# Graph attention and experts on one core: experts' addresses worked out together, one block, the rows' second normalisation at another place, the output bias by a product with ones

## The chip, the cores and the metric

The kernel runs on one core of a Trainium2 chip. The metric is the device time of one execution in microseconds (us). The kernel before took 873.25 us (median of three runs, 872.61 to 873.3).

TensorE (PE) multiplies, VectorE (DVE) and ScalarE (ACT) work on tiles of 128 partitions, GpSimd (POOL) does small elementwise work and issues indirect DMAs, and SyncE (SP) issues the other DMAs. Each engine works through its own list of instructions in order; between engines only semaphores make one wait for another.

## The reference

`x` holds 64 graphs of 128 nodes with 128 features, and `adj` an adjacency matrix for each graph. Cut to what matters:

```python
h0 = graph_mha(n, adj > 0, Wq0, bq0, Wk0, bk0, Wv0, bv0)      # n = layernorm(x); 4 heads of 32
x1 = concat(n, h0)
h1 = graph_mha(x1, adj > 0, Wq1, bq1, Wk1, bk1, Wv1, bv1)
x = x + relu(concat(x1, h1) @ Wout + bout)

m = layernorm(x)                                              # the second normalisation
idx = top_k(m @ Wg + bg, 2)                                   # two of 8 experts for each node
h = gelu(m @ W1[e] + b1[e])                                   # 128 -> 256
x = x + sum over the two chosen experts of (h @ W2[e] + b2[e])
```

There are 8192 rows (nodes). All inputs are float32, and the products are made of float16 or bfloat16 high and low parts, three products for one.

## The kernel before

**Stage 1, the graph part.** The graphs are taken two at a time: 32 units. The program is a list of steps; at step i each engine does a fixed list of jobs, each for the unit that is as many steps behind as the table says. `ORDER`, `ACT_ORDER`, `DVE_ORDER`, `POOL_ORDER` and `SP_ORDER` are these tables (L34 to L44): `("gate", 4)` at step i works on unit i - 4. So a number is a lag, and the place in the table is the place in the engine's own list. The jobs in `PAIRED` run once for two units, a group of four graphs, 16 groups in all. The jobs `root2`, `high2`, `low2` and `ranks` fall on even steps, `gate`, `slots` and `scatter` on odd ones.

**From a group to its slots.** When `output` and `residual` (DVE, L813) have made the new rows of a group, these jobs follow:

- `root2`, POOL (L500): 1/sqrt(variance) and the shift of every row.
- `high2`, ACT (L674): four activations write the normalised rows `xn2` (L680), one more their float16 high part (L684).
- `low2`, POOL (L521): the low part, `pay<-xn,pay` (L525). SP then turns both parts by four DMA transposes into `x2T` (L379).
- `gate`, PE (L1040), then `choose`, DVE (L846): the gate's products, the two best experts, a code for the pair.
- `ranks`, PE and ACT (L1057, L691), and `book`, POOL (L528 to L564): counts for each of the 28 pairs of experts, and from them the place of every row. `book` is a chain of some 20 small instructions.
- `slots`, DVE (L874), and `scatter`, POOL (L566): four indirect DMAs write the rows, their numbers and their code into the buffer `slots` in device memory, sorted by pair of experts in 91 tiles of 128 rows.

PE has `gate` after `scores0` and before `ranks`, `sums1` and `qkv1` in its list; DVE has `slots` and `gate` (`choose`) before the row maxima of `scores0`, which ACT's exponentials (L661) wait for.

The bias of the output product is added by DVE: `og<-bX,bout_bc` (L816) adds it and frees the bank of PSUM, and L825 takes the maximum with zero and adds the old rows.

**Stage 2, the experts.** A second block of the program, entered by all engines together. Every tile belongs to one pair of experts. For tile i, PE makes 12 products with W1 of both experts (L294), ACT the gelu with the pair's bias (L1161, four activations), DVE the high and low parts (L1176, L1178), and PE, two tiles later in its list, 2 products that add b2 (L1225) and 12 with W2 (L1238). DVE adds the old rows (L1189) and POOL scatters the result by an indirect DMA (L1145). SP brings each tile by a DMA transpose (L1129), and the old rows of four tiles by one DMA.

Which weights a product reads is known only when the tile's number is read, so each such operand has its address in a register. PE loads one word with the codes of four tiles (L1096), cuts the number out of it by shifts, and multiplies and adds an address wherever the next operand stands. In the built program those register operations stand between the products: counted for PE over 91 tiles, 1433 that stand alone and 569 fused groups (1707 operations in them), some 16 and 6 for each tile.

Of the kernel before, what the change touches and what calls it, by code (L numbers as in the profile page):

```python
# [18 lines left out]
AX = mybir.AxisListType  # L19

# [14 lines left out]
PAIRED = ("gate", "ranks", "root2", "high2", "low2", "slots", "scatter")  # L35
# [33 lines left out]
def gnn_moe_kernel(nc, x, adj, Wq0, bq0, Wk0, bk0, Wv0, bv0, Wq1, bq1, Wk1, bk1, Wv1, bv1,  # L69
# [33 lines left out]
    with ExitStack() as ctx:  # L103
# [12 lines left out]
        brows = sb("brows", [6 + NB1, P])  # L116
        bcols = sb("bcols", [P, 6 + NB1])
        bq = [bcols[:, 0:1], bcols[:, 1:2]]
# [15 lines left out]
        staged = sb("staged", [P, 2 * E * HID])  # L134
        w1_f = staged[:, 0:E * HID].rearrange("p (e h) -> p e h", e=E)
        w2_f = staged[:, E * HID:2 * E * HID].rearrange("p (e c d) -> p e c d", e=E, c=NC)
        b1_pair = sb("b1_pair", [P, E, E, 2 * NC])
        b2_part = [sb(f"b2_part{k}", [B2_ROWS, E, D], BF16) for k in range(2)]
        b2_rest = sb("b2_rest", [B2_ROWS, E, D])
        b2_rows = sb("b2_rows", [P, E, D], BF16)  # L140
        w1_hi = sb("w1_hi", [P, E, HID], F16)
        w1_lo = sb("w1_lo", [P, E, HID], BF16)
        w2_hi = sb("w2_hi", [P, E, NC, D], F16)
        w2_lo = sb("w2_lo", [P, E, NC, D], BF16)
# [28 lines left out]
        ab = sb("ab", [P, G, 2])  # L173
# [22 lines left out]
        gnn = ctx.enter_context(ExitStack())  # L196

        def ring(depth, name, shape, dt=F32):
            return [gnn.enter_context(nc.sbuf_tensor(f"{name}_{r}", shape, dt)) for r in range(depth)] * (RING // depth)
# [18 lines left out]
        og = ring(2, "og", [P, U, D])  # L218
# [34 lines left out]
        x2_set, st_set, mv_set = sem("x2_set"), sem("st_set"), sem("mv_set")  # L253
        blank_set, blank_in, consts_set = sem("blank_set"), sem("blank_in"), sem("consts_set")
        low_weights, wg_low = sem("low_weights"), sem("wg_low")
        norm_step, root_set, last_paid = sem("norm_step"), sem("root_set"), sem("last_paid")
        xn2_set, hi2_set, lo2_set = sem("xn2_set"), sem("hi2_set"), sem("lo2_set")
        b2_split = sem("b2_split")
# [5 lines left out]

        def n(filled, u):
            return uses(filled, u, UNITS)

# [67 lines left out]
        with nc.Block() as block:  # L335
# [48 lines left out]

            @block.gpsimd
            def _(pool):
# [20 lines left out]
                def constants():  # L407
# [7 lines left out]
                    for k in range(PAYS):  # L415
                        nc.gpsimd.memset(pay[k][:, :, EXPERT + 1:ROW], 0)
# [83 lines left out]
                def root_again(u, r):  # L500
# [767 lines left out]
```

## Time and profile before

| | |
|---|---|
| profiled execution | 871.58 us |
| its span, first to last instruction | 869.8 us |
| median of the runs | 873.25 us |
| busy: PE, DVE, ACT, POOL | 649.3, 553.6, 466.4, 419.8 us |
| mean granted clock of PE | 0.891 of 2.4 GHz |
| stage 1, with its last groups | 0 to about 578 us |
| stage 2: first product, last result's DMA issued | 587.3, 860.7 us |

A profile has one execution. A row of the timeline is an instruction, or several alike that follow each other (xN): its start in us from the span's start, its length, engine, line, operation, tiles, and in square brackets how long the engine had been idle before it and what ended that. PEld is the loading of weights that precedes each product. The time of register operations, waits and branches isn't shown as busy: it is a gap, which the view calls "issue" when nothing else explains it. The ends of PE's instructions are modelled, so distances between products are read from start to start.

### The profile page before, as it was taken

Reading aid. Unit: us, or ns where it says so; the run is one execution under the profiler, and the core shown is the slowest. Engines: PE = TensorE matmul, PEld = TensorE weight load, DVE = VectorE, ACT = ScalarE, POOL = GpSimd, SP = SyncE. Lnnn points to the kernel's source line nnn. Section 1 sums busy time; section 2 is a strip of 40 time slices with the busy share of each in tenths; the row PEclk is TensorE's granted clock in tenths of the full one; section 3 lists DMA queues with packets and bytes.
Section 4 is the critical chain, followed back from the end, with each engine's and each line's share of the span. In section 5 each row is a group of like instructions: output and inputs, shape, how many; then the busy total and the mean of one; then the engine's idle time right before and its main releaser. Section 6 shows DMA issues by size and latency. Waiting matters only on the chain. (4 is left out here: it accounts for less than half of the span.)

```text
span 869.8 us, 24743 instructions
## 1 busy us (share of the span) xinstructions
PE 649.3 (75%) x8271; PEld 497.3 (57%) x8271; DVE 553.6 (64%) x1603; ACT 466.4 (54%) x1413; POOL 419.8 (48%) x862
## 2 busy tenths in 40 slices
PE   2887778778778778778787875008888888888884
PEld 1675557566657657666666664006666566666562
DVE  5798778878878778788787685104444444444442
ACT  4686667568567567657766763104333334334331
POOL 3317276675574575475476446642333333333332
PEclk8898779889899899979989897558999999999997
DMA  8977011110111110110110011103322223222210
GB/s 228 285 256 226 10 45 21 39 46 20 40 45 20 40 47 19 39 52 15 39 52 16 25 40 39 37 31 83 73 67 68 62 70 71 69 67 57 44 42 1
DMA packets 95447, 55.34 MB, mean 64 GB/s; under 512 B 49226, under 2 KB 91629, under 8 KB 95330
## 3 DMA queue, kind: packets, MB, share of 16 engines
q1 hardware_dynamic: 77138, 27.76, 13.9%
q0 software_dynamic: 5984, 13.13, 4.6%
q10 hardware_dynamic: 12208, 12.87, 4.5%
q8 instruction: 75, 1.23, 0.6%
q14 instruction: 42, 0.34, 0.1%
HBM read 17.78 MB, written 27.55 MB: 52 GB/s over the span
## 5 line engine op out<-in xcount | busy, mean ns | idle before, releaser
L661 ACT ACTIVATE pr<-bS,nmax 128x128 f32<-128x128 f32 x512 | 138.9, 382 | 111.6 <-DVE nmax L791 111.5
L1145 POOL DMA_INDIRECT out<-ysum,rows x91 | 89.9, 988 | 193.1 <-DVE ysum L1189 190.2
L1176 DVE CAST hg_hi<-hg 128x512 f16<-128x512 f32 x91 | 45.0, 494 | 141.4 <-ACT hg L1161 129.7
L791 DVE TENSOR_REDUCE nmax<-bS 128x4 f32<-128x512 f32 x128 | 82.1, 683 | 9.0 <-PE bS L973 8.4
L1002 PE MATMUL bT<-ident,pr 128*128 128x128 f32 x512 | 75.5, 294 | 4.0 <-ACT pr L661 4.0
L578 POOL DMA_INDIRECT slots<-pay,slot x64 | 64.4, 1007 | 21.2 <-issue 18.7
L1002 PEld LDWEIGHTS bT<-ident,pr 128*128 128x128 f32 x512 | 64.0, 155 | 6.2 <-ACT pr L661 6.2
L1178 DVE TENSOR_TENSOR hg_lo<-hg,hg_hi 128x512 f16<-128x512 f32 x91 | 63.0, 692 | 3.1
L1161 ACT ACTIVATE hg<-bQ,b_pair 128x128 f32<-128x128 f32 x124 | 35.3, 368 | 54.5 <-PE bQ L294 54.5
L1161 ACT ACTIVATE hg<-bV,b_pair 128x128 f32<-128x128 f32 x120 | 34.3, 369 | 53.2 <-PE bV L294 53.2
L1161 ACT ACTIVATE hg<-bO,b_pair 128x128 f32<-128x128 f32 x120 | 34.2, 368 | 53.2 <-PE bO L294 52.8
L294 PE MATMUL bQ<-xrT,w_hi 128*128 128x128 f16 x248 | 33.2, 226 | 37.6 <-DMA xrT<-slots 25.6
L973 PE MATMUL bS<-k1T,q1T 32*128 32x128 f16 x768 | 35.9, 217 | 28.1 <-ACT k1T L649 17.8
L525 POOL TENSOR_TENSOR pay<-xn,pay 128x512 f16<-128x512 f32 x16 | 18.4, 1153 | 75.2 <-ACT pay L684 75.2
L779 DVE SCALAR_TENSOR_TENSOR q1T<-bO,bcols,q1T 128x256 f16<-128x256 f32 x32 | 15.4, 482 | 60.8 <-ACT q1T L649 60.8
L973 PEld LDWEIGHTS bS<-k1T,q1T 32*128 32x128 f16 x768 | 23.7, 93 | 50.1 <-ACT q1T L649 24.8
L944 PE MATMUL bO<-h0T,wa_hi 128*128 128x256 f16 x32 | 10.2, 318 | 54.0 <-DVE h0T L772 54.0
L505 POOL TENSOR_SCALAR ve<-mv 128x4 f32<-128x4 f32 x16 | 3.7, 233 | 89.2 <-DVE mv L836 89.2
L758 DVE TENSOR_TENSOR pr0T_lo<-bT,pr0T_hi 128x512 f16<-128x512 f32 x64 | 41.5, 683 | 6.0 <-ACT pr0T_hi L629 5.7
L294 PE MATMUL bV<-wa_hi,xT 128*128 128x128 f16 x256 | 44.5, 248 | 0.0
L294 PEld LDWEIGHTS bQ<-xrT,w_hi 128*128 x248 | 14.3, 98 | 50.8 <-issue 46.3
L294 PE MATMUL bV<-xrT,w_hi 128*128 128x128 f16 x240 | 32.2, 226 | 13.1 <-ACT hg L1161 6.8
(258 smaller groups left out, 2493.1 us busy)
## 6 DMA issues: line engine op xcount, KB each, us to landing
slots<-blank ACTq DMA_DIRECT2D x5, 1496.0 KB, 6.2
rows<-slots SPq DMA_DIRECT2D x22, 264.0 KB
slots<-blank ACTq DMA_DIRECT2D x3, 1632.0 KB, 10.9
adj<-in_adj SPq DMA_DIRECT2D x32, 128.0 KB, 2.2
xs<-in_x SPq DMA_DIRECT2D x7, 512.0 KB, 7.3
xrT<-slots SPq DMA_TRANSPOSE x91, 2.6
out<-ysum,rows POOLq DMA_INDIRECT x91, 2.3
staged<-in_L_ffn_W SPq DMA_DIRECT2D x1, 1024.0 KB
```

The costliest lines, as they stand in the source:

```text
L294: last = nc.tensor.matmul(dst, a, b, start=(m == 0), stop=(m == len(terms) - 1))
L525: nc.gpsimd.tensor_tensor(pay_part(k, 1), xn2[:, :, :], pay_part(k, 0), ALU.subtract).then_inc(lo2_set, 1)
L578: nc.gpsimd.indirect_dma_start(slots[:, :], bass.IndirectOffsetOnAxis(slot[j % 2][:, b:b + 1], 0), pay[j % PAYS][:, b, :], None).then_inc( ...
L661: last = nc.scalar.activation(pr[l][r][:, j, a, :], bS[j][:, a * T:(a + 1) * T], ACT.Exp, bias=nmax[l][r][:, j, a:a + 1])
L758: nc.vector.tensor_tensor(prT_lo[l][r][:, j, :, :].rearrange("p a b -> p (a b)"), bT[j][:, :], prT_hi[l][r][:, j, :, :].rearrange("p a b - ...
L791: nc.vector.tensor_reduce(nmax[l][r][:, j, :], bS[j][:, :].rearrange("p (a k) -> p a k", k=T), axis=AX.X, op=ALU.max, negate=True).then_in ...
L973: last = nc.tensor.matmul(bS[j][:, a * T:(a + 1) * T], qT[l][r][hs, qh, ts], kT[l][r][hs, kh, ts], start=False, stop=(qh, kh) == (1, 0) an ...
L1002: last = nc.tensor.transpose(bT[j][:, a * T:(a + 1) * T], pr[l][r][:, j, a, :], ident[:, :])
L1145: nc.gpsimd.indirect_dma_start(flat, bass.IndirectOffsetOnAxis(rows[i // SET % SETS][:, i % SET, D:D + 1].bitcast(U32), 0), ysum[k][:, :], ...
L1161: last = nc.scalar.activation(hg[i % 2][:, c, :], bH[i % 3][:, c * SLOTS:(c + 1) * SLOTS], ACT.Gelu, bias=b1_codes[:, bass.ds(k, 1), c:c + ...
L1176: nc.vector.tensor_copy(hg_hi[i % HIDDEN][:, :, :], hg[i % 2][:, :, :]).then_inc(H_hi, 1)
L1178: nc.vector.tensor_tensor(hg_lo[i % HIDDEN][:, :, :].rearrange("p c t -> p (c t)"), hg[i % 2][:, :, :].rearrange("p c t -> p (c t)"), hg_h ...
```

## The change

1. **Addresses.** The number of each of a tile's two experts is a byte of its own in the table `packed`; PE and ACT load the eight bytes of four tiles at once. The experts' weights and b2 rows lie in one tile `experts`, with all parts of one expert in 2304 bytes of a partition, so that one multiplication gives the base of every operand. All addresses of a half tile are asked for (`to_reg`) ahead of its waits. In the built program PE has no register operation alone any more, and 364 fused groups (1820 operations): four for each tile, two ahead of the products with W1 and two ahead of those of b2 and W2, none between products. ACT reads the bias from `bcols` by two such groups for each tile; the table of pairs of biases (`pair_biases`) is gone.
2. **One block.** Stage 2 stands behind stage 1 in each engine's list with no common entry. PE waits for the banks' last readers, SP for the scatters. The tiles of stage 2 lie where the staged weights were.
3. **Order.** ACT's `high2` is cut in two: `norm2`, the four activations, stands ahead of `scores0`, and the high part behind `rows_h1`. On POOL `book` stands ahead of `low2`. The codes (now two bytes a row) are copied into the rows at the start of `book`.
4. **Output bias.** A product of ones with the three parts of `bout`, 256 columns, opens `output` on PE; DVE's `og` is gone, and L825 reads PSUM and frees the bank. POOL splits `bout` once, at step 2.

```diff
-PAIRED = ("gate", "ranks", "root2", "high2", "low2", "slots", "scatter")
+PAIRED = ("gate", "ranks", "root2", "norm2", "high2", "low2", "slots", "book", "scatter")
-ACT_ORDER = (("rows_x", 0), ("scores1", 2), ("qkv0", 0), ("probs1", 2), ("rows_h0", 1), ("scores0", 0), ("ranks", 5),
-             ("high2", 3), ("qkv1", 1), ("rows_h1", 2), ("probs0", 0))
+ACT_ORDER = (("rows_x", 0), ("scores1", 2), ("qkv0", 0), ("probs1", 2), ("rows_h0", 1), ("norm2", 3), ("scores0", 0),
+             ("ranks", 5), ("qkv1", 1), ("rows_h1", 2), ("high2", 3), ("probs0", 0))
-POOL_ORDER = (("rows_x", -1), ("root2", 3), ("low2", 3), ("ranks", 5), ("scatter", 6))
+POOL_ORDER = (("rows_x", -1), ("root2", 3), ("book", 5), ("low2", 3), ("scatter", 6))
...
+        def numbers(eng, held, i):
+            if i % PACK == 0:
+                at = packed[0:1, i:i + PACK, :].rearrange("p a b -> p (a b)")
+                _, held["loaded"] = nc.values_load_multi_w_load_instructions(
+                    at, engines=[eng], min_val=0, max_val=E - 1, ...)
+            return held["loaded"][2 * (i % PACK):2 * (i % PACK) + 2]
+
+        def expert_part(e, k, c, dt):
+            return experts_flat[:, bass.ds(e * EXPERT_BYTES + k * 2 * HID + c * 2 * P, 2 * P)].bitcast(dt)
...
                 def residual(u, r):
                     dve.wait_ge(fill[BANK["output"]], n("output", u) + 1)
-                    nc.vector.tensor_tensor(og[r][:, :, :], bank_of("output")[:, 0:TOK]...,
-                                            bout_bc[:, :].unsqueeze(1).broadcast_to([P, U, D]),
-                                            ALU.add).then_inc(empty[BANK["output"]], 1)
...
+                    nc.vector.scalar_tensor_tensor(out=x_new, in0=bank_of("output")[:, 0:TOK]..., scalar=0.0,
+                                                   in1=xs[:, u * U:(u + 1) * U, :], op0=ALU.max,
+                                                   op1=ALU.add).then_inc(empty[BANK["output"]], 1)
...
                 def output(u, r):
                     bank_free("output", u)
+                    if u == 0:
+                        pe.wait_ge(bout_split, 6)
+                    nc.tensor.matmul(bank_of("output")[:, 0:TOK], ones_t[:, :],
+                                     bout_rows[:, :].unsqueeze(1).broadcast_to([P, U, D]), start=True, stop=False)
...
                 def first(i):
-                    word, at = word_of(pe, held, i), 8 * (i % 4)
-                    chosen[i] = [pe.snap((word >> k) & 7, min_val=0, max_val=E - 1) for k in (at + 3, at)]
+                    chosen[i] = numbers(ENGINE.PE, held, i)
+                    for e in chosen[i]:
+                        for k, c in W1:
+                            pe.to_reg(e * EXPERT_BYTES + experts_at + k * 2 * HID + c * 2 * P + 2 * (P - 1))
                     pe.wait_ge(xr_in[i % LOADS], 16 * (i // LOADS + 1))
                     if i >= 3:
                         pe.wait_ge(H_gelu, i - 2)
...
                 def second(i):
+                    for e in chosen[i]:
+                        pe.to_reg(e * EXPERT_BYTES + experts_at + ROWS_AT)
+                        for k, c in W2:
+                            pe.to_reg(e * EXPERT_BYTES + experts_at + k * 2 * HID + c * 2 * P)
                     pe.wait_ge(H_lo, i + 1)
```

POOL's list at an even step, from the end of `root2` on, in the kernel before (`shift` and `IOTA` end `root2`, `pay<-xn,pay` is `low2`, what follows is the start of `book`):

```order
L514 TENSOR_SCALAR shift<-shift 128x4 [waits norm_step]
L515 IOTA pay 128x4
L519 CAST pay<-code 128x4 [waits code_set]
L525 TENSOR_TENSOR pay<-xn,pay 128x4x128 [waits hi2_set]
L540 COPY scan<-scan 128x1 [waits picked_set,X_empty]
L541 TENSOR_TENSOR fits<-room,rk 128x112
L542 TENSOR_TENSOR need<-rk,room 128x28
```

The same place now; the second piece begins at the last instructions of `book` and ends with the next step's `rows_x`:

```order
L597 TENSOR_SCALAR shift<-shift 128x4 [waits norm_step]
L598 IOTA pay 128x4
L618 CAST pay<-ab 128x4x2 [waits code_set]
L622 COPY scan<-scan 128x1 [waits picked_set,X_empty]
L623 TENSOR_TENSOR fits<-room,rk 128x112
...
L645 TENSOR_TENSOR room<-grow,need 128x28 [waits book_step]
L646 TENSOR_TENSOR end_at<-end_at,lift 128x28
L605 TENSOR_TENSOR pay<-xn,pay 128x4x128 [waits hi2_set,book_step]
L561 TENSOR_TENSOR xn<-xs,rstd 128x256 [waits adj_in0,ln_ready,V_fill,S_fill1]
```

All of `book`, which waits for `rk` (the semaphore X_empty), now stands ahead of `low2`.

ACT's list at an even step before, from `rows_h0` (h0T) to `probs0`; `pr` are the exponentials, `xn` and `pay` are `high2`:

```order
L642 ACTIVATE h0T<-bQ,bcols 128x256
L661 ACTIVATE pr_0<-bS,nmax_0 128x128 x8
L691 ACTIVATE rk<-bX 128x140
L680 ACTIVATE xn<-pay,shift,root 128x128 x4
L684 ACTIVATE pay<-xn 128x4x128
L649 ACTIVATE q1T<-bO,bcols 128x256
L649 ACTIVATE k1T<-bQ,bcols 128x256
L652 ACTIVATE v_hi<-bV 128x8x32
L642 ACTIVATE h1T<-bX,bcols 128x256
L629 ACTIVATE pr0T_hi<-bT 128x512 x2
```

And now:

```order
L730 ACTIVATE h0T<-bQ,bcols 128x256
L768 ACTIVATE xn<-pay,shift,root 128x128 x4
L749 ACTIVATE pr_0<-bS,nmax_0 128x128 x8
L782 ACTIVATE rk<-bX 128x140
L737 ACTIVATE q1T<-bO,bcols 128x256
L737 ACTIVATE k1T<-bQ,bcols 128x256
L740 ACTIVATE v_hi<-bV 128x8x32
L730 ACTIVATE h1T<-bX,bcols 128x256
L775 ACTIVATE pay<-xn 128x4x128
L717 ACTIVATE pr0T_hi<-bT 128x512 x2
```

The four activations moved ahead of the exponentials, the high part behind `h1T`.

## Rows read from the trace of the kernel before

**Rows 1.** Busy time by stretch, stage 2: PE, PEld, DVE, ACT, POOL; clock, DMA

```profile
600.00:650.00 50.00, 42.79 (x443) 30.41 (x442) 23.30 (x51) 19.45 (x69) 16.52 (x18) 1.00 0.31 72
```

**Rows 2.** Timeline, weight loads of PE, one tile and the next

```profile
700.58 0.11 PEld L294 LDWEIGHTS bQ<-xrT,w_hi 128*128 x2 [0.32 <-issue]
...
701.98 0.22 PEld L1225 LDWEIGHTS bS<-b_rows,ones_t 128*128 128x128 bf16 x2 [0.16 <-issue]
...
702.46 0.10 PEld L1238 LDWEIGHTS bS<-w_hi,hg_hi 128*128 128x128 f16 x1
...
702.68 0.10 PEld L1238 LDWEIGHTS bS<-w_hi,hg_hi 128*128 128x128 f16 x1
...
704.17 0.12 PEld L294 LDWEIGHTS bV<-xrT,w_hi 128*128 x2 [1.02 <-issue]
```

**Rows 3.** Timeline, PE in stage 1: the last output products, the first of sums

```profile
405.97 0.22 PE L1034 MATMUL bX<-wo_lo,h1T 128*128 128x128 bf16 x1
...
406.02 0.22 PE L1037 MATMUL bX<-wo_hi,h1T 128*128 128x128 f16 x1
...
406.08 0.18 PE L1016 MATMUL bO<-v_hi,pr0T_hi 128*128 128x33 f16 x1
...
406.11 0.18 PE L1018 MATMUL bO<-v_lo,pr0T_hi 128*128 128x32 f16 x1
```

**Rows 4.** Timeline, stage 2: the other engines' work for a tile

```profile
702.24 1.14 ACT L1161 ACTIVATE hg<-bQ,b_pair 128x128 f32<-128x128 f32 x4 [1.72 <-PE bQ L294]
...
703.41 0.43 DVE L1176 CAST hg_hi<-hg 128x512 f16<-128x512 f32 x1 [1.35 <-ACT hg L1161]
...
704.48 0.28 DVE L1189 TENSOR_TENSOR ysum<-bS,rows 128x128 f32<-128x128 f32 x1
...
586.30 5.05 SPq L1129 DMA_TRANSPOSE xrT<-slots  x4
```

**Rows 5.** Timeline, stage 1: two steps from one even step's exponentials on

```profile
397.85 2.17 ACT L661 ACTIVATE pr<-bS,nmax 128x128 f32<-128x128 f32 x8 [1.78 <-DVE nmax L791]
...
402.46 1.15 POOL L525 TENSOR_TENSOR pay<-xn,pay 128x512 f16<-128x512 f32 x1 [4.97 <-ACT pay L684]
...
403.64 5.97 SPq L379 DMA_TRANSPOSE x2T<-pay  x4
...
407.01 0.41 DVE L816 TENSOR_TENSOR og<-bX,bout_bc 128x256 f32<-128x256 f32 x1
...
410.93 0.24 POOL L564 TENSOR_TENSOR end_at<-end_at,lift 128x28 f32<-128x28 f32 x1
...
411.79 0.18 PE L294 MATMUL bX<-wg_hi,x2T 128*128 128x8 f16 x1
...
415.44 2.17 ACT L661 ACTIVATE pr<-bS,nmax 128x128 f32<-128x128 f32 x8 [4.64 <-DVE nmax L791]
...
428.54 0.24 POOL L514 TENSOR_SCALAR shift<-shift 128x4 f32<-128x4 f32 x1
...
429.40 2.17 ACT L661 ACTIVATE pr<-bS,nmax 128x128 f32<-128x128 f32 x8 [1.77 <-DVE nmax L791]
...
431.41 0.34 ACT L691 ACTIVATE rk<-bX 128x140 f32<-128x140 f32 x1
...
431.58 1.69 ACT L680 ACTIVATE xn<-pay,shift,root 128x128 f32<-128x128 f32 x4
```

**Rows 6.** Timeline, the last group and the way into stage 2; DMA landing

```profile
551.40 5.03 SPq L379 DMA_TRANSPOSE x2T<-pay  x4
...
557.58 0.19 PE L294 MATMUL bX<-wg_hi,x2T 128*128 128x8 f16 x1 [13.60 <-DMA x2T<-pay]
...
576.80 0.96 POOL L578 DMA_INDIRECT slots<-pay,slot  x1 [0.30 <-issue]
...
583.44 0.94 SPq L1123 DMA_DIRECT2D tab<-slots  x1
...
slots<-pay,slot POOLq DMA_INDIRECT x64, 2.4
```

More of the change, by code:

```diff
@@ L19 @@
 AX = mybir.AxisListType
+ENGINE = mybir.EngineType
 P = 128
@@ L172, in gnn_moe_kernel @@
         topf = sb("topf", [P, G, 2])
-        ab = sb("ab", [P, G, 2])
+        ab = [sb(f"ab{p}", [P, G, 2]) for p in range(2)]
         code = [sb(f"code{p}", [P, G]) for p in range(2)]
@@ L217, in gnn_moe_kernel @@
         hn = [ring(2, f"hn{l}", [P, U, D]) for l in range(2)]
-        og = ring(2, "og", [P, U, D])
+        bout_part = [sb(f"bout_part{k}", [P, D], BF16) for k in range(2)]
+        bout_rest = sb("bout_rest", [P, D])
+        bout_rows = sb("bout_rows", [P, D], BF16)
         bank = {name: pb("b" + name) for name in "XQVO"}
@@ new lines, in gnn_moe_kernel @@
+        xrT = [from_staged((2, SLOTS), F16, 2) for _ in range(LOADS)]
+        hg = [from_staged((2 * NC, SLOTS), F32, 4) for _ in range(2)]
+        hg_hi = [from_staged((2 * NC, SLOTS), F16, 2) for _ in range(HIDDEN)]
+        hg_lo = [from_staged((2 * NC, SLOTS), F16, 2) for _ in range(HIDDEN)]
+        rows = [sb(f"rows{k}", [P, SET, D + 4], I32) for k in range(SETS)]
+        ysum = [sb(f"ysum{k}", [P, D]) for k in range(SCATTERS)]
+        bH = [bank["Q"], bank["V"], bank["O"]]
+        bY = [bank["X"], bS[0], bS[1], bT[0], bT[1]]
@@ new lines, in gnn_moe_kernel @@
+        tab_in, tab_set = sem("tab_in"), sem("tab_set")
+        xr_in = [sem(f"xr_in{k}") for k in range(LOADS)]
+        rows_in = [sem(f"rows_in{k}") for k in range(SETS)]
+        H_fill, H_gelu, H_hi, H_lo = sem("H_fill"), sem("H_gelu"), sem("H_hi"), sem("H_lo")
+        Y_fill, y_set = sem("Y_fill"), sem("y_set")
+        def numbers(eng, held, i):
+            if i % PACK == 0:
+                at = packed[0:1, i:i + PACK, :].rearrange("p a b -> p (a b)")
+                _, held["loaded"] = nc.values_load_multi_w_load_instructions(
+                    at, engines=[eng], min_val=0, max_val=E - 1,
+                    skip_runtime_bounds_check_because="numbers of experts, or zero, as this program wrote them")
+            return held["loaded"][2 * (i % PACK):2 * (i % PACK) + 2]
@@ L265, in n, with filled_in_all @@
+        def expert_part(e, k, c, dt):
+            return experts_flat[:, bass.ds(e * EXPERT_BYTES + k * 2 * HID + c * 2 * P, 2 * P)].bitcast(dt)
+        experts_flat = experts[:, :, :].rearrange("p e b -> p (e b)")
         def n(filled, u):
             return uses(filled, u, UNITS)
+        def filled_in_all(name):
+            fills = [f for work, _ in ORDER for f in ([part + work[3] for part in "qkv"] if work[:3] == "qkv" else [work])
+                     if BANK[f] == name]
+            return sum(due(f, u, UNITS) for f in fills for u in range(UNITS))
@@ L710, in _ @@
                 })
+                act.wait_ge(tab_set, 2)
+                held = {}
+                for i in range(TILES):
+                    columns = [(e * 4 * NC, c) for e in numbers(ENGINE.Activation, held, i) for c in range(NC)]
+                    for at, c in columns:
+                        act.to_reg(at + bcols_at + 4 * (6 + c))
+                    act.wait_ge(H_fill, i + 1)
+                    if i >= 2:
+                        act.wait_ge(H_lo, i - 1)
+                    for q, (at, c) in enumerate(columns):
+                        last = nc.scalar.activation(hg[i % 2][:, q, :], bH[i % 3][:, q * SLOTS:(q + 1) * SLOTS], ACT.Gelu,
+                                                    bias=bcols_b[:, bass.ds(at + 4 * (6 + c), 4)].bitcast(F32))
+                    last.then_inc(H_gelu, 1)
             @block.vector
@@ L1036, in output @@
                                 pe.wait_ge(empty[BANK["rows_h1"]], n("rows_h1", u) + 1)
-                            last = nc.tensor.matmul(dst, w[:, 1, ts], wo_hi[:, c, :], start=False, stop=c == 2)
+                            last = nc.tensor.matmul(dst, w[:, 1, ts], wo_hi[:, c, :], start=False, stop=c == 2 and g == U - 1)
                     last.then_inc(fill[BANK["output"]], 1)
```

285 lines of the change are left out of this document (129 added, 156 removed).

## The prediction

> **What bounds the kernel now.** I read the table of stretches first, to split the span. In stage 2 PE shows 443 products in 50 us at full granted clock [rows 1]. A tile has 26 products, so this is 17.04 tiles in 50 us, 2.93 us a tile, and 91 tiles make 267 us. Then I looked at who ends PE's gaps in the timeline. They are "issue": PE waits for nothing that the profile shows. Between the first weight load of a tile's W1 products and the b2 products pass 1.40 us for 12 products [rows 2]. In the W2 products a group of three takes 0.22 us (702.46 to 702.68), and two register operations stand in it. In stage 1, where no register operation stands between products, equal products of 128 columns with new weights each start 0.055 us apart, and those of 33 columns 0.03 us apart [rows 3]. The array thus needs 26 x 0.055 = 1.43 us for a tile and gets 2.93. The other engines don't bind: ACT has 1.14 us for a tile, DVE runs from 703.41 to 704.76, 1.35 us, and SP issues four transposes in 5.05 us, 1.26 each [rows 4]. So stage 2 is bound by the list of PE's instructions, not by the array.
>
> In stage 1 one even step's exponentials start at 397.85 and the next even step's at 429.40, 31.55 us for two steps [rows 5]. No engine is full there; the steps are a ring of waits. What the reader is to see in it: the transposes of `x2T` are issued at 403.64 and PE uses them at 411.79 without a shown wait, and the odd step's exponentials (415.44, idle 4.64 before) wait for the row maxima, which DVE makes behind `choose`, which waits for `gate`. `low2` starts at 402.46 and `book` only behind it, ending at 411.17 (410.93 + 0.24) [rows 5].
>
> **Part 1, the addresses.** First what one entry of PE's list costs. A product costs the list 0.025 to 0.03 us (the distance of the small ones, [rows 3]). The group of 0.22 us with three products and two register operations then gives (0.22 - 0.08) / 2 = 0.07 us for a lone register operation. The gap ahead of a tile is 0.32 us, and 1.02 where the word is loaded [rows 2]: the load adds 0.70 every fourth tile, 0.175 a tile. A tile of 2.93 us is then 26 x 0.027 = 0.70 for products, 15.7 x 0.07 = 1.10 for lone operations, 0.175 for the load, and 0.95 is left for 6.3 fused groups and 2 waits, 0.115 each.
>
> Now the list has 26 products (0.70), four fused groups and two waits (6 x 0.115 = 0.69), and the load (0.175): 1.57 us, and up to 1.75 if a group of five operations costs a little more than one of three. The array needs 1.43. What a tile takes depends on how far the list runs ahead of the array. If it hides everything that stands between the bursts, a tile takes about 1.65; if nothing, 1.43 + 0.69 + 0.175 = 2.30, and 2.45 with dearer groups. The nearest row is for running ahead: between the last output product (406.02) and the first of `sums0` (406.08) three semaphores are waited for, and the distance is still 0.06 [rows 3]. I take 1.80, nearer to that end. The change is 91 x (2.93 - 1.80) = 103 us less; with the ends, 44 to 116.
>
> The Trainium skill (TensorE: Matmul & The Clock Gate, Back-to-back issue gap) speaks against this: a sustained stream of weight loads and products of 128 columns runs at about 81 ns a product. By that the array would need 26 x 0.081 = 2.1 us a tile and stage 2 would give back about 76 us at most. The trace doesn't agree, with 0.055 [rows 3], though in bursts of 18 products only.
>
> Could another engine or the latency take over at 1.80? From the end of a tile's W1 products to its hidden rows' low part pass about 0.26 + 1.14 + 0.03 + 0.43 + 0.69 + waits, 2.7 us (the gelu starts at 702.24, the W1 products end at about 701.98, DVE starts 0.03 behind ACT; [rows 2, 4]). PE asks for it two tiles later, 3.6 us. DVE's 1.35 and SP's 1.26 plus a DMA of rows for every four tiles (about 1.4) are below 1.80. They would bind if PE fell to 1.5.
>
> **Part 2, `book` ahead of `low2`.** `book` waits for `rk`, which ACT makes behind the exponentials, and takes from 403.61 to 411.17, 7.56 us [rows 5]. Before, `low2` went first. Now `low2` starts behind it, and with it the transposes, `gate`, `choose`, the row maxima and the odd step's exponentials, which stand behind `gate` in the lists of PE and DVE. This makes a new ring, each leg of it read off [rows 5] (and [rows 6] where named):
> - odd exponentials to even ones: 429.40 - 415.44 = 13.96, with two corrections. `og` is gone, less 0.41. The four activations now stand ahead of the exponentials; the shift they need is ready at 428.78, now 428.37, and they take 1.69, so the exponentials start at about 430.1 in place of 429.40: the leg is 14.65.
> - even exponentials to `rk` done: 431.75 - 429.40 = 2.35.
> - `book` 7.65 with its start, `low2` 1.15 and 0.05 to the transposes.
> - transposes to `gate`: 557.58 - 551.40 = 6.18 where PE waited for them [rows 6]; at most 411.79 - 403.64 = 8.15 inside the loop. The four issues took 5.03 there and 5.97 here, so I take 6.6.
> - `gate` to the odd exponentials: 415.44 - 411.79 = 3.65.
>
> The sum is 36.1 us against 31.55: 4.55 us more for each group; 4.1 to 6.1 with the ends. Groups 1 to 15 have a `book` ahead of their `low2`: 15 x 4.55 = 68 us more (62 to 92). What the other edits of stage 1 save at even steps disappears in this wait.
>
> **Part 3, the rest of stage 1.** Moving the activations takes 1.69 + 0.63 us from in front of `q1T` and puts 1.69 where ACT is idle 1.78 waiting for maxima [rows 5]; alone this would save about 1 us in two steps, but the new ring swallows it, and its own 0.7 us of delay is counted above. `og` saves 0.41 in each of the 7 or so steps before the first wait: 3 us. The bias product is 256 columns, two of 0.055, 0.11 us on PE behind whose output DVE is usually late: nothing; at most 32 x 0.11 = 4 us if that cover is gone. POOL's splitting of `bout` stands at step 2, where the fill of the loop waits for DMAs: nothing, at most a few us. The copy of the code stood on POOL before too.
>
> **Part 4, one block.** The last scatter is issued at 576.80 and lands 2.4 us later, 579.2, but SP reads the table at 583.44 [rows 6]. The common entry costs 4.2 us, which go.
>
> **Sum.** -103 + 68 - 3 - 4 = -42. Against the profiled execution's 871.6 us this is 829.6. The median of the runs lies 1.7 us above that execution, so I predict 831 us.
>
> **Rivals.**
> 1. *The list doesn't run ahead* (slower). Each burst waits until its groups of register operations are done, 2.45 us a tile, and `x2T` takes its long 8.15 in the loop. -44 + 92 - 7 = +41, 914 us; with 6.6 for `x2T` +17, 890. The point from which it decides: above 2.26 us a tile stage 2 gives back less than `book` costs. For it: the W1 products' gap ahead is never under 0.3 us [rows 2]. Against it: [rows 3].
> 2. *`low2` has slack that I don't see*, and the pair stays at 31.55 or falls by 1: 110 to 125 us less, about 755. For it: PE shows no wait for `x2T` at 411.79. Against it: the transposes would start over 5 us later, and 8.15 - 6.18 leaves 2 us of slack.
> 3. *PE's list runs fully ahead*, and stage 2 falls to what DVE and SP need, 1.5 us: -130 + 68 - 7 = -69, 804 us.
> 4. *The array itself is slower in stage 2*: the 0.22 us for three products [rows 2] is then the array's pace with operands addressed by registers, not the list's, 0.073 us each. A tile takes 26 x 0.073 = 1.91 and the load's 0.175, 2.08 us: -77 + 68 - 7 = -16, 856 us. For it: no row shows more than 18 such products in a row at 0.055. The figure of the Trainium skill (TensorE: Matmul & The Clock Gate, Back-to-back issue gap) comes out near it.
> 5. *The addresses aren't fewer*: excluded for PE by the built program's counts, open for the load of eight bytes, which could cost more than 0.70; 0.5 us more is 11 us.
>
> **Chances.** Forecast 0.50, rival 1 0.13, rival 2 0.10, rival 3 0.17, rival 4 0.10. A difference under 0.2% (1.7 us) can't be told from none in a measurement of this kernel. Faster comes from the forecast, 2, 3 and 4, less a little where the ends meet: 0.85. Slower 0.13, same 0.02. The forecast's own range is 810 to 850. With rivals 3 and 4 and the near part of 1 the range is 783 to 882; rival 2 and the far part of 1 are left out.
>
> **What would show it.** In the profile after: in stage 2 about 28 tiles in 50 us and the products of a burst 0.055 us apart, with "issue" only ahead of bursts; at odd steps PE waiting for `x2T` some 4 to 6 us and ACT waiting for the row maxima 8 or 9 us in place of 4.64; POOL without its idle 4.97 before `low2`; two steps taking 36 us; the read of the table 2.5 us behind the last scatter's issue. The prediction is wrong if two steps take less than 33 us, if a tile takes over 2.2 us, or if DVE or a DMA ends PE's waits in stage 2.

## The result and the profile after

The kernel after takes 841.1 us (median of 4 runs, 841.0 to 841.9) against 873.3 us before (872.6 to 873.3). The ratio is 0.964, with a 95% interval from 0.962 to 0.965. The prediction was 831 us, and the range from 783 to 882 us holds the time. The profiled execution's span is 839.4 us against 869.8 us.

A gain of 32 us is a small rest of two large terms. The table of stretches shows the first. Its columns are the stretch, then the busy time of PE, PEld, DVE, ACT and POOL, the granted clock and the DMA share. The first row lies in stage 1, the second in stage 2:

```profile
400.00:500.00 100.00, 67.31 (x981) 52.64 (x977) 65.42 (x202) 54.85 (x165) 54.88 (x127) 0.83 0.13 34
700.00:750.00 50.00, 40.91 (x717) 39.90 (x714) 36.99 (x83) 31.28 (x110) 30.67 (x28) 1.00 0.48 109
```

There are 717 products of 26 a tile in 50 us, 27.6 tiles, 1.81 us each. Before, 443 products stood there [rows 1]. The timeline of PE's weight loads shows what makes up the 1.81:

```profile
718.75 0.71 PEld L347 LDWEIGHTS bQ<-staged,experts 128*128 x12
...
720.21 0.71 PEld L347 LDWEIGHTS bV<-staged,experts 128*128 x12
...
721.66 0.71 PEld L347 LDWEIGHTS bO<-staged,experts 128*128 x12
722.33 0.15 PEld L1262 LDWEIGHTS bT<-experts,ones_t 128*128 128x128 bf16 x2
722.44 0.71 PEld L1271 LDWEIGHTS bT<-experts,staged 128*128 128x128 f16 x12
724.59 0.69 PEld L347 LDWEIGHTS bQ<-staged,experts 128*128 x12 [1.44 <-issue]
```

The steps are 1.46, 1.45 and 2.93 us. In two of them nothing is idle: 26 products at 0.056 us, the array's own pace. In the last one there is 1.44 us of "issue". It stands where the next eight bytes are loaded into registers, every fourth tile (1.37 to 1.52 us at the loads between 670 and 745 us). The rows of PE's products put 1.30 us of the same gap down to ACT's gelu. It isn't that: the gelu that this tile waits for is the one of three tiles back, and it ended at 720.82. The runs with other loads, below, show that the gap belongs to the load. The gaps of the kernel before, 0.32 us ahead of each tile and 1.02 us at a load [rows 2], have become 0 and 1.44.

Stage 1 shows the second term. The trace's view of one line (`gs`, the first operation of `choose`, once for each group) gives the durations, then the first and the last start, of the kernel before and then of the kernel after:

```profile
L850 DVE TENSOR_TENSOR gs<-bX,bg_bc x16: 178/184/192, 86.0 to 558.7; 128x32 f32<-128x32 f32 x16
```

```profile
L953 DVE TENSOR_TENSOR gs<-bX,bg_bc x16: 191/192/192, 86.1 to 635.6; 128x32 f32<-128x32 f32 x16
```

Fifteen periods take 549.5 us instead of 472.7 us: 36.6 us each instead of 31.5. These means hold two short periods at the end (34.5 and 29.4 us after, 28.1 and 22.8 before). From the sixth to the thirteenth a period takes 37.4 to 37.9 us, against 31.3 to 32.9 before. The timeline of the kernel after shows the new ring, one leg after the other:

```profile
424.69 2.17 ACT L749 ACTIVATE pr<-bS,nmax 128x128 f32<-128x128 f32 x8 [11.15 <-DVE nmax L898]
...
440.02 2.14 ACT L749 ACTIVATE pr<-bS,nmax 128x128 f32<-128x128 f32 x8
...
442.40 0.18 POOL L622 COPY scan<-scan 128x1 f32<-128x1 f32 x1 [3.71 <-ACT rk L782]
...
449.89 1.15 POOL L605 TENSOR_TENSOR pay<-xn,pay 128x512 f16<-128x512 f32 x1
...
451.07 5.71 SPq L432 DMA_TRANSPOSE x2T<-pay  x4
...
458.06 0.19 PE L347 MATMUL bX<-wg_hi,x2T 128*128 128x8 f16 x1 [6.23 <-DMA x2T<-pay]
...
462.32 2.17 ACT L749 ACTIVATE pr<-bS,nmax 128x128 f32<-128x128 f32 x8 [11.15 <-DVE nmax L898]
```

Read it backwards. The odd step's exponentials (462.32) waited 11.15 us for the maxima. These stand behind `choose`, which waited for `gate` (458.06), which waited 6.23 us for the transposes issued at 451.07. The transposes are issued behind `low2` (449.89), and it stands behind the whole of `book`, which began at 442.40. In the kernel before, the same wait of the exponentials was 4.64 us, and `low2` came first [rows 5]. In sum over the kernel (waits, us in total, times, longest):

```profile
ACT pr L749 <- DVE nmax L898: 167.9, 36, 11.2
...
PE bX L347 <- DMA x2T<-pay: 109.4, 15, 20.7
```

The way into stage 2 is shorter:

```profile
651.20 0.96 POOL L656 DMA_INDIRECT slots<-pay,slot  x1 [0.30 <-issue]
653.70 0.94 SPq L440 DMA_DIRECT2D tab<-slots  x1
```

The table is read 2.5 us behind the issue of the last scatter, against 6.64 us before [rows 6].

The difference of the two spans adds up as follows. The last `gate` is 77 us later (635.1 against 557.6). From there to the table's read pass 18.6 us against 25.9. Stage 2 takes about 103 us less from its first product to its last result's DMA (170.7 against 273.4 us), and 2 us more stand at its two ends. That is +77.5 - 7.2 - 102.6 + 1.9 = -30.4, the difference of the spans.

### The profile page after: what moved, and what is told of

The parts are those of the page before. It is cut to its first block and busy times, and to the rows that moved or that the text cites. A ratio compares the mean times of both kernels' runs of the same rounds, so it can differ in the third digit from the quotient of the medians.

```text
span 839.4 us, 22739 instructions
## 1 busy us (share of the span) xinstructions
PE 565.1 (67%) x8303; PEld 467.7 (56%) x8303; DVE 544.4 (65%) x1571; ACT 463.0 (55%) x1413; POOL 429.2 (51%) x867
## 5 line engine op out<-in xcount | busy, mean ns | idle before, releaser
L669 POOL DMA_INDIRECT out<-ysum,rows x91 | 100.0, 1098 | 77.5 <-DVE ysum L1033 55.1
L347 PE MATMUL bX<-wg_hi,x2T 128*128 128x8 f16 x128 | 7.7, 170 | 112.6 <-DMA x2T<-pay 109.4
L1020 DVE CAST staged<-staged 128x512 f16<-128x512 f32 x91 | 43.2, 475 | 43.1 <-ACT staged L815 39.2
L1022 DVE TENSOR_TENSOR staged<-staged 128x512 f16<-128x512 f32 x91 | 63.0, 692 | 3.1
L815 ACT ACTIVATE staged<-bQ,bcols 128x128 f32<-128x128 f32 x124 | 35.4, 368 | 20.0 <-PE bQ L347 18.3
L347 PE MATMUL bQ<-staged,experts 128*128 128x128 f16 x372 | 26.4, 222 | 29.3 <-issue 20.3
L815 ACT ACTIVATE staged<-bV,bcols 128x128 f32<-128x128 f32 x120 | 34.2, 367 | 20.8 <-PE bV L347 20.6
L815 ACT ACTIVATE staged<-bO,bcols 128x128 f32<-128x128 f32 x120 | 34.2, 368 | 19.3 <-PE bO L347 19.2
L865 DVE TENSOR_TENSOR pr1T_lo<-bT,pr1T_hi 128x512 f16<-128x512 f32 x64 | 41.4, 686 | 1.8 <-ACT pr1T_hi L717 1.7
L886 DVE SCALAR_TENSOR_TENSOR q1T<-bO,bcols,q1T 128x256 f16<-128x256 f32 x32 | 15.4, 482 | 41.7 <-ACT q1T L737 41.7
L717 ACT ACTIVATE pr0T_hi<-bT 128x512 f16<-128x512 f32 x64 | 37.4, 637 | 9.0 <-PE bT L1138 9.0
```

The lines of the kernel that those rows point to most:

```text
L347: last = nc.tensor.matmul(dst, a, b, start=(m == 0), stop=(m == len(terms) - 1))
L669: nc.gpsimd.indirect_dma_start(flat, bass.IndirectOffsetOnAxis(rows[i // SET % SETS][:, i % SET, D:D + 1].bitcast(U32), 0), ysum[k][:, :], ...
L717: nc.scalar.activation(prT_hi[l][r][:, j, :, :].rearrange("p a b -> p (a b)"), bT[j][:, :], ACT.Copy).then_inc(T_hi[j], 1)
L815: last = nc.scalar.activation(hg[i % 2][:, q, :], bH[i % 3][:, q * SLOTS:(q + 1) * SLOTS], ACT.Gelu, bias=bcols_b[:, bass.ds(at + 4 * (6 + ...
L865: nc.vector.tensor_tensor(prT_lo[l][r][:, j, :, :].rearrange("p a b -> p (a b)"), bT[j][:, :], prT_hi[l][r][:, j, :, :].rearrange("p a b - ...
L886: nc.vector.scalar_tensor_tensor(out=dst[l][r][:, 1, :], in0=bank_of(f)[:, 0:TOK], scalar=bias[l], in1=dst[l][r][:, 0, :], op0=ALU.add, op ...
```

## The experiments

Twelve kernels were run, each beside the kernel before (medians of 872.8 to 874.1 us). In the names, low2 first means the kernel after with low2 ahead of book; where norm2 stands behind ranks, high2 does too.

| kernel | median us | ratio to before, 95% interval |
|---|---|---|
| low2 first | 759.1 | 0.869 (0.866 to 0.871) |
| before, with ranks first on POOL | 934.3 | 1.070 (1.066 to 1.073) |
| low2 first, norm2 behind ranks | 757.4 | 0.867 (0.865 to 0.869) |
| low2 first, og by VectorE | 772.2 | 0.884 (0.882 to 0.886) |
| after, norm2 behind ranks | 825.7 | 0.945 (0.943 to 0.947) |
| low2 first, addresses singly | 849.6 | 0.974 (0.972 to 0.976) |
| low2 first, loads of 4 bytes | 746.8 | 0.856 (0.852 to 0.860) |
| low2 first, loads of 16 bytes | 779.3 | 0.892 (0.889 to 0.895) |
| low2 first, two words | 744.4 | 0.851 (0.848 to 0.854) |
| low2 first, norm2 behind ranks, loads of 32 bytes | 787.3 | 0.901 (0.897 to 0.905) |
| low2 first, norm2 behind ranks, loads of 2 bytes | 744.0 | 0.852 (0.849 to 0.855) |
| the same, seven row buffers | 740.9 | 0.849 (0.847 to 0.851) |

### The order on GpSimd, in both kernels

```
-POOL_ORDER = (("rows_x", -1), ("root2", 3), ("book", 5), ("low2", 3), ("scatter", 6))
+POOL_ORDER = (("rows_x", -1), ("root2", 3), ("low2", 3), ("book", 5), ("scatter", 6))
```

> The kernel after with GpSimd's two blocks exchanged back: low2 ahead of book, as before. Theory A (low2 behind book lengthens the ring x2T, gate, choose, exps, rk, book, low2): the two-step period falls from the 37.6 us of the kernel after to about 32 us, PE's mean wait for x2T from 20.7 to under 17 us, 15 periods give 80 to 90 us back, and the time is 750 to 765 us. Rival B (the longer period of stage 1 comes from the changed scalar order or the output bias, not from low2's place): the period stays at 36 to 38 us and the time above 820 us. In both, stage 2 stays at 1.8 us a tile.

Measured: 759.1 us, 82 us less than the kernel after. The last `gs` starts at 550.8, and PE's wait for `x2T` all but goes. The two views, `gs` and the waits of 200 to 520 us:

```profile
L953 DVE TENSOR_TENSOR gs<-bX,bg_bc x16: 182/183/192, 85.9 to 550.8; 128x32 f32<-128x32 f32 x16
```

```profile
PE bX L347 <- DMA x2T<-pay: 3.4, 6, 0.7
```

A period is 31.0 us, and theory A holds. The same 100 us of stage 1 as shown for the kernel after hold 1196 products of PE instead of 981, and the granted clock is 0.90 instead of 0.83:

```profile
400.00:500.00 100.00, 80.31 (x1196) 63.84 (x1194) 79.43 (x238) 67.40 (x201) 60.68 (x147) 0.90 0.12 33
```

Rival B is out. The expectation's mean wait compared the wrong thing: 20.7 us was the longest wait, of the last group, not the mean.

The same edit in the other direction, in the kernel before:

```
-POOL_ORDER = (("rows_x", -1), ("root2", 3), ("low2", 3), ("ranks", 5), ("scatter", 6))
+POOL_ORDER = (("rows_x", -1), ("root2", 3), ("ranks", 5), ("low2", 3), ("scatter", 6))
```

> The kernel before with one edit: GpSimd's ranks block stands ahead of low2, as in the kernel after. Theory A: this edit alone makes the ring longer; the two-step period goes from 31.5 to 36 to 38 us and the time from 873 to 945 to 965 us. Rival B (low2's place costs only together with the other moves of the scalar order): the time stays within 10 us of 873 us. Stage 2 stays at 2.93 us a tile.

`gs` again:

```profile
L850 DVE TENSOR_TENSOR gs<-bX,bg_bc x16: 190/192/192, 87.3 to 623.6; 128x32 f32<-128x32 f32 x16
```

Measured: 934.3 us, 61 us more. A period is 35.8 us. The mechanism holds in the old kernel too, but the size was set too high: the exchange costs 61 us there and 82 us in the kernel after.

### The norm's place on ScalarE

First with low2 ahead of book, where the ring is open (`low2` doesn't wait for `book`, so the chain doesn't close on itself):

```
-... ("rows_h0", 1), ("norm2", 3), ("scores0", 0), ("ranks", 5), ("qkv1", 1), ("rows_h1", 2), ("high2", 3), ...
+... ("rows_h0", 1), ("scores0", 0), ("ranks", 5), ("norm2", 3), ("high2", 3), ("qkv1", 1), ("rows_h1", 2), ...
```

> The kernel after with low2 ahead of book, and norm2 and high2 also back in their old places of ScalarE's order (together, behind ranks). Theory A: the norm move costs or gives almost nothing; within 6 us of the kernel with low2 ahead of book alone (750 to 765 us). Rival B (norm2 ahead of the odd exps delays the ring by its own 0.7 us and more, 15 times): 10 to 15 us faster than that kernel. Rival C (norm2's early place is what lets high2 and low2 start early): 15 to 40 us slower than that kernel.

Measured: 757.4 us against 759.1, and the runs of the two overlap (756.7 to 757.9 and 757.4 to 759.8). The move is worth under 3 us there. Then the same edit in the kernel after itself, with book first:

> The kernel after with one edit: norm2 and high2 back in their old places of ScalarE's order (behind ranks), book still ahead of low2 on GpSimd. GpSimd's exchange cost 61 us in the kernel before and 82 us in the kernel after. Theory N (with book first, norm2 ahead of the odd exps delays the ring that sets the period, 0.7 to 1.5 us in each of 15 rounds): 10 to 22 us faster than 841, 819 to 831 us. Rival M (the difference comes from VectorE's and PE's other changes, the bias product and og): within 5 us of 841 us. Rival H (high2 behind ranks starts low2 later still): slower than 846 us.

`gs` again:

```profile
L953 DVE TENSOR_TENSOR gs<-bX,bg_bc x16: 190/191/192, 86.6 to 621.6; 128x32 f32<-128x32 f32 x16
```

The timeline of ACT in it:

```profile
417.57 2.17 ACT L749 ACTIVATE pr<-bS,nmax 128x128 f32<-128x128 f32 x8 [9.78 <-DVE nmax L898]
...
432.26 2.17 ACT L749 ACTIVATE pr<-bS,nmax 128x128 f32<-128x128 f32 x8 [1.41 <-DVE nmax L898]
434.27 0.34 ACT L782 ACTIVATE rk<-bX 128x140 f32<-128x140 f32 x1
434.44 1.69 ACT L768 ACTIVATE xn<-pay,shift,root 128x128 f32<-128x128 f32 x4
```

Measured: 825.7 us, 15.4 us less, and a period of 35.7 us. Theory N holds: the same 1.7 us of activations cost 15 us ahead of the exponentials once these are on the ring, and almost nothing where they are not. From odd to even exponentials it is 14.69 us here and 15.33 in the kernel after, 0.64 of the 1.0 us by which the mean period falls; the rest was not followed. The edit moves `high2` too. In the kernel after `low2` shows no idle ahead of it (449.89), so it did not wait for `high2`; what `high2` costs in ACT's list at either place was not separated. With both in their old places the exchange on GpSimd costs 825.7 - 757.4 = 68.3 us. So the norm's place explains 14 of the 21 us between 61 and 82.

### The output bias

```
-nc.tensor.matmul(bank_of("output")[:, 0:TOK], ones_t[:, :], bout_rows..., start=True, stop=False)
+nc.vector.tensor_tensor(og[r][:, :, :], bank_of("output")..., bout_bc..., ALU.add)
...
```

With it the maximum reads `og` again, and POOL doesn't split `bout`.

> The kernel after with low2 ahead of book, and the output bias added by VectorE in an operation of its own (og) again, without the product with ones. Theory A (the removed VectorE operation was short and mostly beside PE's work): 0 to 8 us slower than the kernel with low2 ahead of book alone. Rival B (og stood on the ring of stage 1): 32 periods by 0.4 us or more, 12 to 25 us slower. Rival C (the extra product costs PE more than the operation cost VectorE): 2 to 10 us faster.

`gs` again:

```profile
L958 DVE TENSOR_TENSOR gs<-bX,bg_bc x16: 178/183/192, 86.4 to 563.9; 128x32 f32<-128x32 f32 x16
```

Measured: 772.2 us, 13.1 us more. The last `gs` is 13.1 us later, so all of it arises in stage 1: 0.41 us for each of 32 steps. That is the whole duration of `og` [rows 5], as rival B had it. This is the balance of both edits, the operation that comes and the product that goes. Where the ring through `book` is open, nothing covers VectorE's small operation.

### The addresses, together or singly

This undoes only the grouping, in the kernel with low2 first. Layout and byte loads stay as in the kernel after:

```
-for e in chosen[i]:
-    for k, c in W1:
-        pe.to_reg(e * EXPERT_BYTES + experts_at + k * 2 * HID + c * 2 * P + 2 * (P - 1))
...
-for e in chosen[i]:
-    pe.to_reg(e * EXPERT_BYTES + experts_at + ROWS_AT)
-    for k, c in W2:
-        pe.to_reg(e * EXPERT_BYTES + experts_at + k * 2 * HID + c * 2 * P)
```

> The kernel with low2 ahead of book, but the addresses of the experts' parts are again worked out singly, each just ahead of the product that uses it first (18 lone register operations a tile among the 26 products), instead of in two groups ahead of the tile's two bursts; layout and byte loads stay as in the kernel after. By the prediction's prices (product 0.027, lone register operation 0.07, a load of eight bytes 8 x 0.25 every four tiles as the loads' runs showed): 26 x 0.027 + 18 x 0.07 + 0.5 + 0.1 = 2.6 us a tile, with the waits 2.4 to 2.9, so 91 x 0.8 = 70 us slower than 759, 810 to 860 us. Rival Q (the layout in bytes and the loaded numbers brought most of stage 2's gain, not the grouping): under 2.1 us a tile, under 786 us.

A stretch of stage 2 in the table of stretches, and weight loads of PE in the timeline:

```profile
700.00:750.00 50.00, 41.92 (x465) 36.57 (x463) 22.69 (x51) 20.11 (x71) 16.82 (x17) 0.83 0.27 68
```

```profile
729.71 0.91 PEld L347 LDWEIGHTS bV<-staged,experts 128*128 x12
730.73 0.21 PEld L1255 LDWEIGHTS bT<-experts,ones_t 128*128 128x128 bf16 x2
730.96 0.95 PEld L1264 LDWEIGHTS bT<-experts,staged 128*128 128x128 f16 x12
734.01 0.96 PEld L347 LDWEIGHTS bO<-staged,experts 128*128 x12 [2.10 <-issue]
```

Counted in its built program, 16 lone operations and 2 fused groups stand in PE's list for each tile (the 18 of the expectation together), against 16 and 6 in the kernel before.

Measured: 849.6 us, 90.5 us more, 2.80 us a tile (465 products in 50 us). A burst of 12 products with register operations among them lasts 0.91 to 0.96 us instead of 0.71. So of the 103 us that stage 2 gave, some 90 come from the grouping, and what is left for layout and byte loads together is about 12. The granted clock in this stretch is 0.83 and not 1.00, but that is not what makes it slow. The 0.83 is a mean of stretches at 1.00 and at 0.50. Stretches with a low phase and without one can be compared in the same trace, from one load of registers to the next, four tiles:

```profile
653.85 0.95 PEld L347 LDWEIGHTS bV<-staged,experts 128*128 x12 [2.30 <-issue]
...
665.33 0.86 PEld L347 LDWEIGHTS bO<-staged,experts 128*128 x12 [2.16 <-issue]
...
676.79 1.19 PEld L347 LDWEIGHTS bQ<-staged,experts 128*128 x12 [2.23 <-issue]
```

```profile
654.00:665.00 11.00, 9.34 (x104) 7.27 (x102) 5.28 (x12) 4.56 (x16) 3.72 (x4) 1.00 0.29 73
665.00:677.00 12.00, 9.55 (x107) 8.48 (x108) 5.28 (x12) 4.56 (x16) 4.19 (x5) 0.85 0.30 68
```

The first four tiles take 11.48 us at the full granted clock, the next four 11.46 us with a low phase of 3.4 us. So the 90 us are the list's and not the clock's.

### What a load of registers costs

PE's list stops at the load of eight bytes. These runs change how many registers one load fills. The first edit, and with 8 in place of 2 the second:

```
-        PACK = 4
+        PACK = 2
```

> The kernel with low2 ahead of book, but a load of four bytes every two tiles instead of eight every four. Theory L (one latency per load): 1.45 + 1.35/2 = 2.1 us a tile instead of 1.8, 91 tiles: 25 to 33 us slower than 759, 784 to 792 us. Rival R (a cost per register loaded): the same count of registers in all, 757 to 763 us, with gaps half as long and twice as many.

> The kernel with low2 ahead of book, but a load of sixteen bytes every eight tiles. Theory L: 1.45 + 1.35/8 = 1.62 us a tile, 91 tiles: 14 to 17 us faster than 759, 742 to 746 us, the gap still 1.3 to 1.4 us. Rival R: 757 to 763 us, a gap of 2.6 to 2.8 us every eight tiles. Rival T (VectorE with 1.40 us of work a tile or GpSimd with a transfer issued every 1.4 us holds the tile at 1.7 us or more): 750 to 757 us, with PE waiting for H_lo or y_set.

Measured: 746.8 and 779.3 us. Both theories miss, in both runs, and in the same sense. Smaller loads are faster, larger ones slower. Weight loads of PE at loads of 4 bytes, then of 16 bytes:

```profile
624.23 0.71 PEld L347 LDWEIGHTS bO<-staged,experts 128*128 x12
626.23 0.69 PEld L347 LDWEIGHTS bQ<-staged,experts 128*128 x12 [0.50 <-issue]
```

```profile
637.51 0.71 PEld L347 LDWEIGHTS bV<-staged,experts 128*128 x12
642.41 0.75 PEld L347 LDWEIGHTS bO<-staged,experts 128*128 x12 [3.40 <-issue]
644.61 1.32 PEld L347 LDWEIGHTS bQ<-staged,experts 128*128 x12
```

The gap is 0.50 us for 4 registers, 1.44 for 8 and 3.40 for 16. Between these, a register costs (1.44 - 0.50) / 4 = 0.24 and (3.40 - 1.44) / 8 = 0.25 us, and some 0.5 us of each load is missing from the gap. The kernel with single addresses shows where it is. There the list isn't ahead of the array, nothing hides the load, and its gap is 2.10 us for 8 registers (up to 2.30), 0.26 to 0.29 each. So each load has a cover of about 0.55 us, or somewhat more: products already given to the array, and many small loads use it more often than few large ones. The runs fix the price of each further register, but not whether a load has a fixed part besides. In the kernel before, a load of a single register added 0.70 us to the gap (1.02 against 0.32, [rows 2]), though two fused groups stand beside it in the built program and belong to this. If a part of it is fixed, the cover is longer by as much.

After the gap of 3.40 us the next bursts also run slower (1.32 us for 12 weight loads). The granted clock is 0.50 (1.2 GHz) from about 643.0 to 646.3 us, behind the idle time. A tile takes 50 / (624 / 26) = 2.08 us in 640 to 690 us, at a mean granted clock of 0.90, where the gap alone would give 1.45 + 3.40 / 8 = 1.88. The other 0.2 us, 18 us in 91 tiles, fit these slow bursts: the two tiles from 642.41 to 646.91 take 4.50 us in place of 2.9. This made 16 bytes dearer than the count says.

```
-at = packed[0:1, i:i + PACK, :]
+at = packed_words[0:1, i // 2:i // 2 + 2]
...
+return [on.snap((word >> k) & 7, min_val=0, max_val=E - 1) for k in (low, low + 8)]
```

> The kernel with low2 ahead of book, but the numbers of four tiles are loaded as two words instead of eight bytes, and each tile's two numbers are cut out of a word by shift and mask. In that kernel stage 2 goes 1.45 us a tile for three tiles, and the fourth has 1.3 to 1.4 us of idle array at the load. Theory L (a load costs one latency that the array drains in, whatever the count of registers): the gap stays at 1.2 to 1.5 us, 755 to 762 us. Rival R (each register loaded costs 0.15 us or more): the gap falls to 0.4 to 0.9 us, 10 to 25 us faster than 759. Rival S (the four register operations per tile that shift and mask bring break the run-ahead): over 765 us.

Measured: 744.4 us, 14.7 us less. It agrees with the cost per register: the count of registers matters, not that of bytes, since one load still brings eight bytes. At most loads 0.18 to 0.25 us of "issue" is left, less than rival R's 0.4 to 0.9. The other tiles step by 1.45 us, but some wait 0.2 to 1.6 us more, and what ends these waits is a DMA (waits of PE, 600 to 700 us):

```profile
PE bO L350 <- DMA staged<-slots: 3.7, 4, 1.2
PE bV L350 <- DMA staged<-slots: 2.1, 2, 1.5
```

Three more runs went after the fastest version, with norm2 and high2 behind ranks. The expectation for 32 bytes was written before the cost per register was known:

> The best combination so far: low2 ahead of book, norm2 and high2 in their old places behind ranks on ScalarE, and a load of 32 bytes every sixteen tiles. Theory L: 1.45 + 1.35/16 = 1.53 us a tile, 91 x 0.26 = 24 us off 757, 731 to 737 us, if nothing else becomes the bound. Rival R (a cost per register): 755 to 762 us. Rival T (VectorE or GpSimd holds the tile near 1.6 us): 738 to 745 us.

PE's weight loads after one load of registers:

```profile
648.52 1.20 PEld L347 LDWEIGHTS bO<-staged,experts 128*128 x12 [7.18 <-issue]
```

Measured: 787.3 us, a miss by 50 us. The gap is 7.18 us for 32 registers, (7.18 - 3.40) / 16 = 0.24 us for each register above 16. The granted clock is 0.50 here too, from 646 us, in the gap, to 652.5.

```
-        PACK = 4
+        PACK = 1
```

> The kernel of the norm experiment (low2 first, norm2 and high2 behind ranks; 757 us), with a load of two bytes for every tile. From the gaps at 4, 8 and 16 bytes (0.45, 1.5 and 3.4 us beyond the 1.45 us step) theory R2: each register loaded takes 0.25 us of PE's list, of which some 0.6 us lie behind products already given to the array. Two registers, 0.5 us, then lie wholly behind: no gap, 1.45 us a tile, 91 x 0.35 = 32 us less, 725 to 730 us; up to 740 us if the transposes of the tiles (2.5 to 4.4 us each, four in flight) or the list with its two loads a tile become the bound. Rival L2 (a load of any size costs a fixed stop of 0.3 us or more): 0.3 to 0.45 us a tile over 1.45, 750 to 765 us.

A stretch of stage 2, and PE's longest entry among the waits of 590 to 690 us:

```profile
590.00:640.00 50.00, 47.97 (x822) 45.95 (x819) 42.88 (x95) 35.99 (x127) 35.97 (x32) 1.00 0.54 124
```

```profile
PE bV L347 <- DMA staged<-slots: 2.4, 3, 0.9
```

Measured: 744.0 us. The load's gap is gone, as R2 said. But a tile takes 50 / (822 / 26) = 1.58 us and not 1.45, and the time is 4 us above R2's upper bound. PE now waits for the transposed rows of a tile, 5.1 us in these 100 us, 0.08 us a tile. Deeper buffers for them:

```
-        LOADS, HIDDEN, SET, SETS, BEHIND = 4, 4, 4, 3, 2
+        LOADS, HIDDEN, SET, SETS, BEHIND = 7, 4, 4, 3, 2
```

> The kernel with two bytes loaded for every tile, and seven buffers instead of four for the tiles' transposed rows, so that the transposes are issued up to seven tiles ahead. Theory D (with the loads hidden, the transposes' landing sets the tile): 5 to 15 us faster than with four buffers. Rival R2 (the array's 1.45 us step was already reached with four): within 2 us of it.

Measured: 740.9 us (739.7 to 743.1) against 744.0 (741.6 to 746.6). The runs overlap, so neither text is confirmed. PE still shows waits of up to 1.0 us for the transposes, so more of them in flight did not take the waits away; whether SP's queue or the transfer itself sets them was not tried. At 0.849 of the kernel before, and by the medians 740.9 / 841.1 = 0.881 of the kernel after, it is the fastest version that was run.

## Why the prediction was right, point by point

- **Stage 2, -103 us.** Measured -102.6, and 1.81 us a tile where 1.80 was taken. But this is two errors that cancel. The list runs ahead completely between bursts (a step of 1.45 us, the array's pace), where I took a value between hidden and not hidden. And the load leaves 1.44 us every fourth tile, 0.36 a tile, where I took 0.70, 0.175 a tile, from a load of a single word [rows 2]. I had named the dearer load among the rivals and put 11 us on it. The step that was wrong: a load was priced as one operation, while it costs 0.24 us more for each further register. The price of register operations among the products held roughly: undoing the grouping alone cost 90 us, where the prediction's prices gave 70.
- **The pace of the array.** Rival 4 falls. In stage 2 all 26 products of a tile come every 0.056 us, over three tiles on end. The Trainium skill (TensorE: Matmul & The Clock Gate, Back-to-back issue gap) gives about 81 ns for such a stream; this trace doesn't agree.
- **`book` ahead of `low2`, +68 us.** The ring is the one that was drawn, and the size is short: the last `gate` comes 77.5 us later, by the starts of `gs` 76.8 / 15 = 5.1 us a period in place of 4.55. In the period from 424.69 to 462.32 the legs are: odd to even exponentials 15.33 (14.65 predicted), to `book` 2.38 (2.35), `book` 7.49 and `low2` to the transposes 1.18 (8.85 for both), transposes to `gate` 6.99 (6.6), `gate` to the odd exponentials 4.26 (3.65). The sum is 37.6 against 36.1. The mis-sized terms are the first and the last two. Each was read in a profile where the ring did not yet hold. That the 68 us came as near to 77 as they did is in part luck: the prediction multiplied one figure by 15, but by the starts of `gs` the first three periods are only 2.6 to 3.1 us longer than before, and the other twelve 5.7 us in the mean. The granted clock is lower with the ring closed (0.83 against 0.90 with low2 first), which fits longer legs of PE's work; how much of the 1.5 us is its doing was not measured. Rival 2, slack for `low2`, falls with PE's wait of 6.23 us. Two of the signs were set too low with the ring: that wait was to be 4 to 6 us, and ACT's for the row maxima 8 or 9, where it is 11.15.
- **The norm's move.** Counted as 0.7 us of delay on the ring, 10 us in all; measured 15.4 us. That it costs nothing off the ring held.
- **`og`, -3 us.** The prediction took 0.41 us off the ring's first leg and counted 3 us for the steps ahead of the ring. Neither was tried: `og` was not put back by itself in the kernel after. With the ring open, its removal is worth 13 us.
- **One block, -4 us.** From the last scatter's issue to the table's read it is 2.50 us in place of 6.64, 4.1 us less. The way from the last `gate` is 7.2 us shorter in all.
- **The sum.** Predicted -42, measured -32. (Rival 1's turning point of 2.26 us a tile counts the 7 us of `og` and the entry as well; against `book`'s 68 us alone it is 2.18.) Stage 1 was put at +65 and is +77.5; the shorter way into stage 2 gives 3 us of this back.

One step stays open. In stage 1 the kernel with low2 first and `og` back is close to the kernel before; yet its last `gs` starts at 563.9 and not at 558.7. The norm's move explains 1 to 2 us of the 5, the rest was not taken apart.

## What to carry to other kernels

A block that is only moved in one engine's list must be followed through everything that waits behind it: here 7.5 us of `book`, put ahead of a 1.15 us operation on which a ring of four engines hung, took back most of what a better instruction list had won. Price an operation only when you know whether it is on the ring: the same move of 1.7 us of work cost 1 us a period on it and nothing off it. Keep register operations in groups between bursts, where the array's queue covers them, and fill few registers with one load, not more than the cover hides.

## What the runs showed of the hardware

- A load into PE's registers takes 0.24 to 0.25 us more for each register more that it fills: gaps of 0.50, 1.44, 3.40 and 7.18 us for 4, 8, 16 and 32 registers. The Trainium skill (Runtime: NRT & Kernel Launch, Instruction fetch mechanics) gives about 200 ns a register. These loads are from on-chip memory, and the trace is near it and somewhat above. Whether a load has a fixed part besides is open.
- Of a load's time, about 0.55 us or more stays hidden where the list had run ahead of the array (1.44 us of gap for 8 registers there, 2.10 to 2.30 where it had not).
- 26 products with new weights each, 128 columns, come every 0.056 us over eight tiles on end in the kernel with loads of 16 bytes, at the granted clock 1.00.
- Register operations among products slow a burst of 12 from 0.71 to 0.91 us and more, at the granted clock 1.00 too. The same addresses, worked out in four fused groups between the bursts, did not show at all: the step stayed at 1.45 us.
- Behind a gap of 3.40 us the granted clock was 0.50 for some 3.3 us, and 12 weight loads took 1.32 us in place of 0.71. In a gap of 7.18 us it had fallen before the gap ended. With gaps of 1.44 us it stayed at 1.00 from 700 to 750 us.
